# Attention and routed experts in one kernel: the instruction streams of all engines written out in a new order

## The edit

What is computed stays the same, but for the order and the following parts. All streams up to the first group of experts are written out call by call in place of the loop, each engine with an order of its own. The projection and the copy of its result out of PSUM are calls of half a quad. The shared expert of quad 0 begins between the last quads of attention, and quad 1 runs ahead of and around the first turns of the experts' rows. SyncE loads two chunks of expert weights, then zeroes the slots, then loads the rest; splitting of the last two chunks comes after the scatters on GpSimd. The steps that make the places of the returned rows follow expert groups 2 to 5, in four parts (they stood behind group 11), and each set of 8 small products becomes one instruction. At the end experts' rows of quads 0 to 6 are added and stored before the last shared product is done; only quad 7 is left, with its experts' part added beforehand. TensorE runs 14 extra matmuls of ones ahead of its first work. In the list of on-chip arrays the experts' buffers are declared ahead of `yT`, `move`, `moved` and `rest`.

Core of the diff, in the order SyncE, GpSimd, ScalarE, VectorE, TensorE:

```diff
+        FINISHED = {3: (0,), 4: (1,), 5: (2,), 6: (3, 4), 7: (5,)}
...
-            for n in range(E // EC):
-                if n >= 2:
-                    sp.wait_ge(we_lo, n - 1)
+            def load_experts(n):
                 e = slice(n * EC, n * EC + EC)
                 sp.dma_start(w_raw[:, n % 2], gate_up[e].rearrange("e h f -> h e f")).then_inc(ld_we[n], 16)
-            sp.dma_start(w_dn[:], down.rearrange("e f h -> f e h")).then_inc(ld_wd, 16)
+
+            load_experts(0)
+            load_experts(1)
             sp.wait_ge(k_set, 1)
             spare = x_slots[E * CAP:E * CAP + SPARE * P, :].rearrange("(r p) d -> p r d", p=P)
             sp.dma_start(spare, zero_rows[:].unsqueeze(1).broadcast_to([P, SPARE, ROW])).then_inc(zero_st, 16)
-
             heads = x_slots[0:E * CAP, :].rearrange("(e r) d -> r e d", e=E)[0:P]
             sp.dma_start(heads, zero_rows[:].unsqueeze(1).broadcast_to([P, E, ROW])).then_inc(zero_st, 16)
+            sp.dma_start(w_dn[:], down.rearrange("e f h -> f e h")).then_inc(ld_wd, 16)
+            for n in range(2, E // EC):
+                sp.wait_ge(we_lo, n - 1)
+                load_experts(n)
...
+                if q == 0:
+                    for landed in scat:
+                        sp.wait_ge(landed, 16 * NT // 2)
                 for j, n in enumerate(windows(q)):
                     sp.dma_start(h_rows[:, n % NT, :], x_slots[bass.ds(rows[j], P), :]).then_inc(xg_ld[q % NQ], 16)
 
             sp.wait_ge(win_rdy, 1)
-            for landed in scat:
-                sp.wait_ge(landed, 16 * NT // 2)
             for q in range(NQ):
                 load_windows(q)
             y_tiles = y_slots.rearrange("(n p) d -> p n d", p=P)
...
+            scale_heads(0, 2 * D, 1, v_rdy)
+            scale_heads(0, 0, 0, q_rdy)
+            scale_heads(1, 2 * D, 1, v_rdy)
+            scale_heads(1, 0, 0, q_rdy)
+            scale_heads(2, 2 * D, 1, v_rdy)
+            scale_heads(2, 0, 0, q_rdy)
+            weights_lo(0)
+            split_lo(0)
...
+            scatter(7, 0)
+            scatter(7, 1)
+            split_lo(2)
+            split_lo(3)
             for q in range(NG):
                 scale_rows(q)
+                if 1 <= q <= 2:
+                    hT_lo(q + 1)
                 if 5 <= q < 9:
...
+            decay_exp()
+            decay_power()
+            std(rs1, mv1, var1, std1, 0)
+            take_w_c()
+            std(rs1, mv1, var1, std1, 1)
+            square(0)
+            std(rs1, mv1, var1, std1, 2)
+            head_norms(0)
+            square(1)
+            round_masks()
+            head_norms(1)
+            std(rs1, mv1, var1, std1, 3)
+            split_hi(0)
+            weights_hi(0)
+            qT_copy(0)
+            square(2)
+            wb_copy(0)
+            qT_copy(1)
+            std(rs1, mv1, var1, std1, 4)
+            split_hi(1)
...
+            silu_shared(1, 0)
+            hi_shared(0, 3)
+            silu_shared(1, 1)
+            split_hi(3)
+            hi_shared(1, 0)
+            hi_shared(1, 1)
+            silu_shared(1, 2)
+            yT_copy(0)
+            silu_shared(1, 3)
+            tanh_rows(0)
+            hi_shared(1, 2)
+            hT_hi(3)
+            tanh_rows(1)
+            x_hi(0)
+            hi_shared(1, 3)
+            tanh_rows(2)
+            x_hi(1)
+            yT_copy(1)
+            x_hi(2)
+            tanh_rows(3)
+            silu_experts(0)
+            over_windows(x_hi_and_tanh, silu_experts, nothing, take_y, lambda k: silu_shared(C1, k))
...
             def end_shared(hi):
                 lo_shared(hi - 1, KC - 1)
-                add_shared(hi - 1)
+                add_experts(NQ - 2)
+                rows = gathered(NQ - 1)
+                r = xres[:, Q * (NQ - 1):Q * NQ, :]
+                v.tensor_tensor(r, r, rows, ALU.add).then_inc(last_sum, 1)
+                dve.wait_ge(last_sum, 1)
+                dve.wait_ge(yT_mm, NQ)
+                v.tensor_tensor(r, ps_y[:].rearrange("p (j d) -> p j d", d=D), r, ALU.add).then_inc(fin, 1)
...
+                if 2 <= q <= 5:
+                    return_rows(q - 2)
+
+            def return_rows(part):
+
+                if part == 0:
+                    link(v.scalar_tensor_tensor(out=shift[:], in0=first[:], scalar=float(P), in1=base[:], op0=ALU.mult,
+                                                op1=ALU.subtract))
+                if part < 3:
+                    per_expert = (shift, base, slack)[part]
+                    link(v.tensor_tensor(move[:].rearrange("p (c j) e -> p c j e", j=Q), hot[:, :, 1:1 + Q, :].bitcast(F32),
+                                         per_expert[:].unsqueeze(1).unsqueeze(1).broadcast_to([P, NQ, Q, E]), ALU.mult))
+                    link(v.tensor_reduce(moved[:, part], move[:], AX.X, ALU.add))
+                else:
+                    link(v.tensor_tensor(rest[:], pos[:], moved[:, 1], ALU.subtract))
+                    link(v.scalar_tensor_tensor(out=rest[:], in0=rest[:], scalar=float(P), in1=moved[:, 2], op0=ALU.is_ge,
+                                                op1=ALU.mult))
+                    link(v.tensor_tensor(rest[:], moved[:, 0], rest[:], ALU.subtract))
+                    v.tensor_tensor(gpos[:], pos[:], rest[:], ALU.add).then_inc(gpos_rdy, 1)
 
             def nothing(q):
                 pass
...
+            place(7)
+            act_shared(0, 2)
+            tables()
+            act_shared(0, 3)
+            lo_shared(0, 2)
+            lo_shared(0, 3)
+            act_shared(1, 0)
+            read_tables()
+            act_shared(1, 1)
+            lo_shared(1, 0)
+            act_shared(1, 2)
+            lo_shared(1, 1)
+            act_shared(1, 3)
+            add_shared(0)
+            x_lo(0)
+            lo_shared(1, 2)
+            lo_shared(1, 3)
+            x_lo(1)
+            x_lo(2)
+            act_experts(0)
+            add_shared(C1 - 1)
+            over_windows(x_lo, act_experts, copy_actT, nothing, lambda k: act_shared(C1, k))
             shared(C1, NQ)
             end_shared(NQ)
...
-                if c == 0:
+            def project(c, half):
+                if c == 0 and half == 0:
                     pe.wait_ge(wc_rdy, 1)
                 pe.wait_ge(ld_xT[c], 16)
-                for j in range(Q):
-                    if j % 2 == 0 and c >= 1:
-                        pe.wait_ge(qkv_sb, 2 * (c - 1) + j // 2 + 1)
+                if c >= 1:
+                    pe.wait_ge(qkv_sb, 2 * (c - 1) + half + 1)
+                for j in range(2 * half, 2 * half + 2):
                     at = Q * P * c + P * j
                     last = te.matmul(pair[:, j, 0:QKV], xT[:, at:at + P], w_c[:], start=True, stop=True)
-                    if j % 2:
-                        last.then_inc(qkv_mm, 1)
+                last.then_inc(qkv_mm, 1)
 
             def v_by_k(c):
...
+            def run_up(n):
+
+                for _ in range(n):
+                    te.matmul(pair[:, 3, QKV:QKV + P], ones[:], ones[:], start=True, stop=True)
...
+            run_up(14)
+            center_weights()
+            pe.wait_ge(k_id, 1)
+            project(0, 0)
+            project(0, 1)
+            project(1, 0)
+            project(1, 1)
+            project(2, 0)
+            v_by_k(0)
+            turn_q(0)
+            project(2, 1)
+            v_by_k(1)
+            project(3, 0)
+            turn_q(1)
+            fold_wo(0)
+            project(3, 1)
+            attend(0)
+            project(4, 0)
+            v_by_k(2)
+            turn_q(2)
...
+            gate_up_shared(0, 0)
+            rank_tokens(2)
+            attend(5)
+            gate_up_shared(0, 1)
+            route(3)
+            v_by_k(6)
+            v_by_k(7)
+            rank_tokens(3)
...
+            gate_up_shared(0, 3)
+            gate_up_shared(1, 0)
+            down_shared(0, 0)
+            down_shared(0, 1)
+            turn_tables()
+            gate_up_shared(1, 1)
+            down_shared(0, 2)
+            gate_up_shared(1, 2)
+            down_shared(0, 3)
+            gate_up_shared(1, 3)
+            down_shared(1, 0)
+            turn_y(0)
+            down_shared(1, 1)
+            turn_x(0)
+            turn_x(1)
+            down_shared(1, 2)
+            down_shared(1, 3)
+            turn_x(2)
+            gate_up_experts(0)
+            turn_y(1)
+            over_windows(turn_x, gate_up_experts, turn_act, down_experts, lambda k: gate_up_shared(C1, k))
             shared(C1, NQ)
             end_shared(NQ)
...
```

More of the change, by code:

```diff
@@ L245, in of_windows, with over_windows @@
             return table(cells[0:1, Q * q:Q * q + Q], engine, most)
[L247 to L253, removed]
+        def over_windows(turn_x, gate_up, turn_act, down, trail):
+            for k in range(1, NG + 2):
                 if k + 2 < NG:
@@ L404, in scale_rows @@
                                 ).then_inc(xg_rdy, 1)
[L406 to L422, removed]
```

(266 more changed lines are left out.)

282 lines of the change are left out of this document (118 added, 164 removed).

## What the kernel has to compute

```python
# x + attention(layernorm(x))
q, k, v = l2norm(h @ Wq + bq), l2norm(h @ Wk + bk), h @ Wv + bv      # by head, 16 heads of 8
x = x + ((q @ k.T / n ** sigmoid(m)) @ v) @ Wo + bo
# x + ffn(layernorm(x))
logits = h @ router_w.T                       # (4096, 16)
score  = sigmoid(top-1 logit), the other experts get 0
routed = (up * silu(gate)) @ down_proj[e],    gate, up = split((score * h) @ gate_up_proj[e])
shared = (silu(h @ shared_gate_w.T) * (h @ shared_up_w.T)) @ shared_down_w.T      # inner width 512
x = x + shared + routed
```

## The kernel as it stood

| | us |
|---|---|
| median of 3 runs | 251.86 |
| lowest, highest | 250.22, 256.98 |
| profiled execution's own time | 249.72 |
| span of the profiled execution | 248.0 |

### Profiler output for the unedited kernel

The page is one execution under the profiler, slowest core; times in us unless marked ns, Lnnn a source line. Parts: engine busy times, 40 slices in busy tenths (PEclk is TensorE's granted clock), DMA queues, the critical chain, the costliest instruction groups (busy, mean ns, idle before and its releaser), DMA issues.

```text
span 248.0 us, 3672 instructions
## 1 busy us (share of the span) xinstructions
PE 199.0 (80%) x1053; PEld 156.2 (63%) x1053; DVE 160.7 (65%) x458; ACT 117.2 (47%) x235; POOL 121.9 (49%) x143
## 2 busy tenths in 40 slices
PE   0594599798895999753994699999968999999950
PEld 0244266576674777642772589999846778777830
DVE  1557679999999257435664255666496576677644
ACT  2422457858447164810353356655334545645530
POOL 5005278738978726477204327731006676666600
PEclk9997979999999599976798589999999999999996
DMA  4999021990110000111344403733331132331305
GB/s 120 280 332 310 7 85 47 287 262 23 35 36 33 27 31 33 45 44 55 76 97 110 114 0 75 174 90 87 90 112 34 42 85 47 83 90 42 81 11 170
DMA packets 33399, 23.54 MB, mean 95 GB/s; under 512 B 2914, under 2 KB 30564, under 8 KB 33380
## 3 DMA queue, kind: packets, MB, share of 16 engines
q1 hardware_dynamic: 30752, 18.85, 27.9%
q0 software_dynamic: 2048, 4.26, 6.1%
q10 hardware_dynamic: 580, 0.20, 0.4%
HBM read 13.87 MB, written 9.44 MB: 94 GB/s over the span
## 4 chain that ended last, share of the span: by engine, by line
PE 53%; DVE 23%; SPq 7%; ACT 5%; issue 4%; DMA 3%; POOL 3%; DVEq 1%
PE quad_banks L1043 8%; PE quad_banks L1045 8%; PE quad_banks L1044 8%; PE bank L1094 4%; DVE qkv L702 3%; PE bank L1226 3%; SPq L271 3%; DVE st L667 3%; PE bank L1194 3%; DVE ss L711 3%; PE bank L1096 3%; PE bank L1095 3%; DMA w_raw<-L_ffn_gate_up_proj 3%; PE bank L1036 2%; PE bank L1215 2%
## 5 line engine op out<-in xcount | busy, mean ns | idle before, releaser
L434 POOL DMA_INDIRECT h_rows<-y_slots,gpos x32 | 32.8, 1024 | 33.6 <-DVE gpos L949 17.7
L393 POOL DMA_INDIRECT x_slots<-h_rows,pos x32 | 31.1, 972 | 17.3 <-DVE pos L774 8.0
L514 ACT ACTIVATE sg_act<-quad_banks 128x512 f32<-128x512 f32 x32 | 19.2, 599 | 38.8 <-PE quad_banks L1045 38.8
L781 DVE TENSOR_TENSOR s_act<-quad_banks,sg_act 128x512 f32<-128x512 f32 x32 | 22.0, 689 | 20.2 <-ACT sg_act L514 20.2
L365 POOL TENSOR_TENSOR qkv<-qkv,rn 128x512 f32<-128x512 f32 x16 | 16.9, 1075 | 32.0 <-DVE rn L719 32.0
L993 PE MATMUL quad_banks<-w_c,xT 128*128 128x384 f32 x64 | 26.1, 558 | 0.6 <-issue 0.6
L520 ACT CAST s_spl<-s_act 128x512 fp32r<-128x512 f32 x32 | 19.6, 613 | 7.2 <-DVE s_act L781 7.2
L786 DVE TENSOR_TENSOR s_spl<-s_act,s_spl 128x512 fp32r<-128x512 f32 x32 | 22.8, 712 | 0.3
L1094 PE MATMUL bank<-s_spl,sdT 128*128 128x512 f32 x32 | 15.0, 470 | 7.3 <-DVE s_spl L786 7.3
L993 PEld LDWEIGHTS quad_banks<-w_c,xT 128*128 128x128 f32 x64 | 13.7, 226 | 10.4 <-issue 5.0
L667 DVE BATCH_NORM_STATS2 st<-xres 128x6 f32<-128x128 f32 x64 | 13.7, 276 | 8.5 <-ACT xres L469 5.4
(11 more groups left out here) (163 smaller groups left out, 533.9 us busy)
## 6 DMA issues: line engine op xcount, KB each, us to landing
h_rows<-x_slots SPq DMA_DIRECT2D x47, 66.0 KB, 1.9
y_slots<-yg SPq DMA_DIRECT2D x11, 256.0 KB, 2.3
xT<-L_attn_x_turned SPq DMA_DIRECT2D x8, 256.0 KB, 6.7
xres<-L_attn_x SPq DMA_DIRECT2D x8, 256.0 KB, 6.3
w_raw<-L_ffn_gate_up_proj SPq DMA_DIRECT2D x4, 512.0 KB, 5.3
out<-xres SPq DMA_DIRECT2D x8, 256.0 KB, 2.8
x_slots<-zero_rows SPq DMA_DIRECT2D x1, 1056.0 KB, 11.3
x_slots<-zero_rows SPq DMA_DIRECT2D x1, 990.0 KB, 9.7
```

Source lines behind the costliest of these rows:

```text
L393: g.indirect_dma_start(out=x_slots, out_offset=bass.IndirectOffsetOnAxis(ap=pos[:, t:t + 1], axis=0), in_=h_rows[:, t, :], in_offset=None) ...
L434: g.indirect_dma_start(out=h_rows[:, t, 0:D], out_offset=None, in_=y_slots, in_offset=bass.IndirectOffsetOnAxis(ap=gpos[:, t:t + 1], axis= ...
L781: v.tensor_tensor(s_act[:, k % 2], pair[:, 2 * (k % 2) + 1], sg_act[:, k % 2], ALU.mult).then_inc(s_act_rdy, 1)
```

## Timing with the edit

The edit saved 7.8% of the run time.

| | before | after |
|---|---|---|
| median, us | 252.47 (4 runs) | 232.48 (4 runs) |
| lowest, highest, us | 250.22, 256.98 | 231.57, 235.7 |
| profiled execution's own time, us | 249.72 | 231.57 |
| its span, us | 248.0 | 229.8 |
| mean granted TensorE clock | 0.922 | 0.946 |

The ratio is 0.9224, with a 95% interval of 0.9129 to 0.9319: 7.8% faster, 20 us by the medians and 18.2 us between the two profiled spans. The forecast was 237 us (228 to 245).

The account below looks back on a forecast made before the run. No engine is full over the whole span; waits between in-order streams at four places cost the time. Savings 3 + 8 + 3 + 2 = 16 us, less 1, take 251.9 to 237 us, range 228 to 245.

Parts of the forecast that it names:

- Holes in the drain and ahead of the experts: End of attention and lead into the experts: filling TensorE's holes with shared products and loading and scaling earlier saves 8 us.
- The opening: Start of the kernel: square(1) ahead of the expert weights' split on ScalarE saves 3 us, kept because VectorE is saturated next.
- The places of the returned rows: Chain from move to the next s_act, 6.6 us: in parts within groups 2 to 5 it saves 3 us net.
- The tail: After the last shared product: adding quads 4 to 7 becomes one add and one store, saving 2 us.
- The other side: Late quads: a wait pulled forward on ScalarE or VectorE stalls each 1 to 2 us, end 256 us; chance of slower 0.04.
- calls that block a stream: In the new order: calls that block a stream take 1 us off the 16 us of savings.

## Looking back

### Why the prediction was right on the time and wrong in two of its terms

**Main cause.** The kernel went from 252.5 to 232.5 us mainly because work of the shared expert, which had to be done anyway, was put where TensorE had waited: between the last quads of attention, and between the first turns (transposes) of the experts' rows. Two runs show it. With only the lead-in to the experts taken over (the shared products of the second quad interleaved with the turns, and the rows' scaling started earlier), the old kernel took 247.3 us instead of 252.5: 5.2 us. With the two shared products that stand amid the last attention quads moved back behind them, the new kernel took 238.6 us: about 6 us given back, by the ratios to the kernel before (0.9454 against 0.9224). Together that is some 11 of the 20 us, a rough sum, since one was measured in the old kernel and the other in the new one. The places of the returned rows and the tail behind the experts are worth about 6 us together (247.3 to 240.95 us with both added). What is left for all other reordering of the attention stage is 2 to 3 us: the old loop order in an otherwise new kernel cost 8.5 us, and 6 of them are the two shared products.

**Holes in the drain and ahead of the experts, 8 us.** The prediction took half of two holes: the end of attention, where TensorE was busy 4.39 of 8 us, and the third turn of the experts' rows, which waited 2.19 us. The place was right and the size too small: about 11 us. The 8 does not come out of the lines that it named: 3.6 and 2.2 us idle are 5.8, and half of them 2.9, so that the figure came close was in part luck. The traces show what these lines leave out. First, the waits go on over the whole way from the last placing to the first expert product. With the lead-in alone this way shrank from 29.3 to 24.4 us: 3.0 us less idle, and 1.9 us less busy time for the same 72 matmuls, at a granted clock of 0.84 in place of 0.78. Second, moved work leaves the path: with the two products put back behind attention, that way was 3.2 us longer, with 2.95 us more work on TensorE. Third, the row gathers at the end start earlier: with the products put back they were late, the last addition waited for them for 3.58 us, and the end came 6.8 us later where the last transpose was 4.3 us later.

A filled hole also kept the clock up for a while, but that gain did not last. From 70 to 80 us the new kernel ran at a granted clock of 1.00 and did 60 matmuls in 9.1 us busy; with the two products put back and the hole left open (1.56 us at 69.3 us) it ran at 0.56, near the lower of its two levels (1.2 against 2.4 GHz), and did 35 in 9.2 us. The Trainium skill's page "TensorE: Matmul & The Clock Gate", section "What's actually happening", says that a monitor in hardware sets the array's clock by how busy TensorE has lately been; these windows agree, as from 60 to 70 us TensorE was busy 9.0 us in the first and 8.3 in the second. But the 2.3 us that the slower kernel was behind at the fourth quad's placing were gone at the sixth's, where it was 0.6 us ahead.

The filling has a price, which the gain covers: ScalarE changes its function table two more times (5 loads in place of 3). One change, by ScalarE's timeline of the kernel after:

```profile
76.60 0.28 ACT L493 ACTIVATE rs<-mv,eps_col 128x4 f32<-128x4 f32 x1
76.90 1.28 ACT L550 ACT_TABLE_LOAD   x1
78.19 0.60 ACT L550 ACTIVATE sg_act<-quad_banks 128x512 f32<-128x512 f32 x1
```

The Trainium skill's page "ScalarE: Activation LUTs", section "What ACT_TABLE_LOAD costs", gives 1283 ns for the load and 1380 ns of drain with it. The load agrees with the 1.28 us here; the drain does not show, as 1.59 us (78.19 less 76.60) pass from the start of the root to the start of the silu.

**The opening, 3 us.** This step failed. It rested on ScalarE's second square, which waited for the load of the expert weights before and stands ahead of it in the new order. The reading of the wait was right, the conclusion was not: "VectorE is saturated next, time won here stays won" holds only as far as VectorE is full, to about 76 us. The one change that the prediction named, ScalarE's square ahead of the weights' copies, made in the old kernel alone, put the third quad 1.5 us ahead and left the total at 253.5 against 253.1 us (ratio 0.9965, 0.9906 to 1.0024). In the new kernel the lead at the last projection was 8.3 us and at the last placing 5.3. Of the 2.3 us that the extra matmuls give at the start, 2.1 were still there when the fifth quad was placed, at about 86 us, and none for the sixth, at 93; without these matmuls the kernel took 232.3 us, with them 232.5. Behind the projections VectorE is no longer full, and waits between engines and TensorE's clock set the pace. In the kernel with the extra matmuls a wait of 1.88 us (0.67 without them) and a fall of the clock 2 us later (eight matmuls of 1.16 us together took 1.83) used the lead up. Every kernel run passes such a low stretch near the last placing (0.67 from 110 to 120 us before, 0.52 from 100 to 110 after).

**The places of the returned rows, 3 us.** The hole was read rightly (TensorE waits 3.60 us behind it before), but moving the block into the groups gained nothing that can be measured. The new kernel with the block put back behind the last group, its small products still merged, took 232.1 us, as with the parts spread (232.5), though TensorE still waited 2.16 us behind the block. By the traces the merge saves 1.4 us at that place. The parts save 2.3 there, lose up to 1.0 in the groups that they delay and 0.6 in the next wait, and do not bring the gathers forward, since these wait for the last store of the experts' results. So for moving it the right figure was near 0, and for merging about 1.4, which the prediction did not count. Both figures are read from single traces, and those with and without the block differ by 1.4 us already ahead of the experts, where their code is the same.

**The tail, 2 us.** It was to come from adding only the last quad's rows behind the last shared product. From the last transpose to the end went 7.5 us before and 4.2 after, by the timelines: 3.3 us. The additions now fall into the last two quads and lengthen their pace (transpose to transpose 9.0 and 7.1 us before, 9.4 and 7.5 after), 0.8 us back. That leaves 2.5. It was not run on its own.

**The other side, 256 us.** The fear was that waits pulled forward on ScalarE and VectorE would delay every late quad. It did not come: the last placing was 5.3 us earlier than before. The silu amid attention was the stated danger and turned out to be part of the largest gain.

**The sum.** Counted were 8 for the holes, 5 for the places and the tail, 3 for the opening, less 1 for calls that block a stream: 15. The runs give about 11, about 6 and, for all other reordering of attention, 2 to 3: 20 us. So the 4.5 us between 237 and 232.5 are mostly the holes, and the total is close because the 3 us of the opening and the 3 of the moved places, which did not come as told, stood in for gains that were not counted. Of the 6 us for the places and the tail the traces explain 1.4 by the merge, 2.5 by the tail and 0.7 by the parts; the rest is not accounted for, and may be spread, as the profiled run with the lead-in alone was already 2.5 us behind the one with the places and the tail added when its first expert product began.

### What to carry to other kernels

Time won in front of a full engine is kept only until that engine stops being full; before counting an opening, look whether the stage behind it is bound by the same engine up to its last dependent. Independent work that must be done anyway is best placed into the holes of the latency-bound drain: it leaves the path behind it, and what waits on that path starts earlier. A stretch at the higher clock is not by itself a gain at the end; look whether the lead is still there some quads later. Before moving a block off the path, ask what waits for its result: here the gathers waited for a store and not for the places. When a tail is shortened, a second chain (here the gathers, about 49 us long, started by the last expert store) comes within a microsecond or two of being the end.

### What was not expected of the hardware

Two kernels whose timelines agree within 0.3 us up to 69 us parted at a single hole: with 1.56 us idle on TensorE the granted clock of the next ten us was 0.56, with the hole filled 1.00. The kernel before, busy 9.3 us from 60 to 70, still had 0.98 from 70 to 80, where it was busy only 7.5 us, and 0.68 in the ten behind. And 14 float32 matmuls of ones at the start (28 passes, 6.14 us busy) made the centring product behind them 0.88 us long instead of 1.62, and the first copy 2.3 us earlier, yet no end came earlier for it.
